# Three attention stages: exponentials two head groups ahead of the copy of transposed probabilities, with four probability buffers

**Profile.** How to read it: one execution, slowest core, us unless ns; L and a number is a source line. 1 busy time by engine, 2 the same in 40 slices (tenths; PEclk the granted TensorE clock), 3 DMA queues, 4 the chain that set the end, 5 groups by cost and what they waited for, 6 DMA issues and landing times. The chain is left out here.

```text
span 1307.1 us, 27071 instructions
## 1 busy us (share of the span) xinstructions
PE 930.4 (71%) x8079; PEld 711.0 (54%) x8079; DVE 830.5 (64%) x2193; ACT 708.8 (54%) x2761; POOL 379.5 (29%) x806
## 2 busy tenths in 40 slices
PE   3999999974300000479995999999999878777663
PEld 3777777753200000468874777777777635444462
DVE  4455554545999778875554666666666536787635
ACT  2776766745300000222226989889998636777633
POOL 2133333322600100230000244545444334555400
PEclk8999999986755555589997999999999767999987
DMA  6400000001312230100000000000000000000001
GB/s 161 112 2 0 0 0 0 1 1 44 27 24 33 34 64 0 57 9 1 0 0 1 2 2 0 0 0 0 0 0 2 2 0 2 0 0 0 1 1 32
DMA packets 29850, 20.09 MB, mean 15 GB/s; under 512 B 6960, under 2 KB 28352, under 8 KB 29552
## 3 DMA queue, kind: packets, MB, share of 16 engines
q1 hardware_dynamic: 27648, 17.22, 6.8%
q10 hardware_dynamic: 2144, 2.18, 0.6%
HBM read 15.18 MB, written 4.21 MB: 15 GB/s over the span
## 5 line engine op out<-in xcount | busy, mean ns | idle before, releaser
L413 ACT ACTIVATE plain_prob<-plain_psc,plain_negmax 128x128 f32<-128x128 f32 x512 | 183.4, 397 | 0.0
L963 PE MATMUL dtw_hi_bank<-const_f_sb,dtw_enter 16*128 16x16 f32 x2 | 0.6, 366 | 180.3 <-PEq L908 180.3
L413 ACT ACTIVATION_READ_ACCUMULATOR plain_prob<-plain_psc,plain_negmax 128x1 f32 x512 | 122.1, 238 | 0.0
L451 DVE TENSOR_REDUCE plain_negmax<-plain_psc 128x4 f32<-128x512 f32 x128 | 87.8, 686 | 38.5 <-PE plain_psc L270 38.3
L628 ACT ACT_TABLE_LOAD x3 | 3.8, 1283 | 195.0 <-PEq L960 183.6
L963 PEld LDWEIGHTS dtw_hi_bank<-const_f_sb,dtw_enter 16*128 16x128 f32 x2 | 0.5, 306 | 180.4 <-issue 180.4
L333 PE MATMUL plain_ppt<-const_f_sb,plain_prob 128*128 128x128 f32 x512 | 79.6, 279 | 23.9 <-DVE plain_prob L443 23.5
L413 ACT ACTIVATE rope_prob<-rope_psc,rope_negmax 128x128 f32<-128x128 f32 x256 | 90.5, 378 | 5.5 <-DVE rope_negmax L451 5.5
L443 DVE TENSOR_TENSOR plain_prob<-plain_prob,plain_share 128x512 f32<-128x512 f32 x128 | 88.8, 694 | 4.4
L413 ACT ACTIVATE causal_prob<-causal_psc,causal_negmax 128x128 f32<-128x128 f32 x256 | 90.6, 378 | 1.6 <-DVE causal_negmax L451 1.6
L425 ACT ACTIVATE plain_probT<-plain_ppt 128x512 f32<-128x512 f32 x128 | 78.7, 615 | 23.4 <-PE plain_ppt L333 22.7
(11 more groups left out here) (388 smaller groups left out, 2645.2 us busy)
## 6 DMA issues: line engine op xcount, KB each, us to landing
raw_L_attn_w_qkv<-in_L_attn_w_qkv_dram SPq DMA_DIRECT2D x3, 512.0 KB, 11.3
w_L_ffn_c_fc<-in_L_ffn_c_fc_dram SPq DMA_DIRECT2D x1, 1536.0 KB, 7.2
w_L_attn_w_qkv<-in_L_attn_w_qkv_dram SPq DMA_DIRECT2D x1, 1536.0 KB, 6.2
dist_dram<-dtw_a SPq DMA_DIRECT2D x4, 256.0 KB, 2.3
out_dram<-x_all SPq DMA_DIRECT2D x1, 1024.0 KB, 5.1
cost_dram<-dtw_cost SPq DMA_DIRECT2D x3, 258.0 KB, 4.0
dtw_here<-cost_dram SPq DMA_DIRECT2D x3, 258.0 KB
dtw_above<-cost_dram SPq DMA_DIRECT2D x3, 258.0 KB
```

The costliest lines, as they stand in the source:

```text
L413: ins = act.activation(prob[ge % 2][:, n * P:(n + 1) * P], psc[ge % 4][:, n * P:(n + 1) * P], ACT.Exp, bias=negmax[:, ge % 4, n:n + 1], ac ...
L451: dve.tensor_reduce(negmax[:, gm % 4, :], psc[gm % 4][:, :].rearrange("p (h k) -> p h k", h=4), AX.X, ALU.max, negate=True).then_inc(max_r ...
L963: pe.matmul(hi_bank[:, 0:NB], enter[:, :], consts["ident"][0:NB, 0:NB], start=True, stop=True).then_inc(hi_made, 1)
```

**Starting point.**

| what | value |
|---|---|
| median of three runs | 1306.47 us (1304.64 to 1307.22) |
| profiled execution, its own time | 1308.84 us |
| its span, first to last instruction | 1307.1 us |
| busy, share of the span | TensorE 71%, VectorE 64%, ScalarE 54%, GpSimd 29% |
| exponentials run, causal | 37.7 to 278.5 us |
| exponentials run, plain | 707.8 to 1037.6 us |
| exponentials run, rope | 1064.6 to 1233.1 us |

**Computes.**

```python
dots = jnp.einsum('bhnd,bhmd->bhnm', q, k) * scale      # causal: masked above the diagonal
attn = jax.nn.softmax(dots, axis=-1)
out = jnp.einsum('bhnm,bhmd->bhnd', attn, v)
out = jnp.transpose(out, (0, 2, 1, 3)).reshape(b, n, HEADS * DIM_HEAD)
out = out @ w_out + b_out                               # plain: then a layer norm with gamma, beta
...
x = _layernorm(x + attention(x))
```

**Change tried.** ScalarE's exponentials run two groups ahead of its copy of transposed probabilities instead of one, into four probability buffers instead of two. VectorE normalises group t+1 and reduces group t+3 in slot t, and TensorE makes the scores of groups t+4 and t+5. To have the projections ready in time, the items of rope and causal get other slots and offsets; those of plain stay. In rope, keys and values get a semaphore each, and GpSimd prepares the keys one batch earlier.

```diff
     if rope:
-        ITEMS = [("q0", 1, 1), ("y", 2, -1), ("xt", 3, 2)]
+        ITEMS = [("xt", 0, 2), ("q0", 1, 2), ("y", 2, -1)]
     elif G == 4:
-        ITEMS = [("q0", 0, 1), ("k0", 0, 1), ("v0", 1, 1), ("q1", 1, 1), ("y", 2, -1),
-                 ("k1", 3, 1), ("v1", 3, 1), ("xt", 3, 2)]
+        ITEMS = [("q1", 0, 1), ("k1", 1, 1), ("v0", 1, 1), ("xt", 1, 2), ("y", 2, -1),
+                 ("q0", 3, 2), ("k0", 3, 2), ("v1", 3, 1)]
...
-        prob = pair("prob", [P, SPAN])
+        prob = [sb(f"prob{i}", [P, SPAN]) for i in range(4)]
...
TensorE:
-                        bs = b + (g + 2) // G
+                        bs = b + (g + 4) // G
                         if g % 2 == 0 and exists(bs):
-                            score_pair(bs, (g + 2) % G, (p + (g + 2) // G) % 2, t + 2)
+                            score_pair(bs, (g + 4) % G, (p + (g + 4) // G) % 2, t + 4)
...
ScalarE:
-                        be, ge = b + (g + 1) // G, (g + 1) % G
+                        be, ge = b + (g + 2) // G, (g + 2) % G
                         if exists(be):
-                            wait(act, max_ready, t + 2)
-                            wait(act, prob_turned, t)
+                            wait(act, max_ready, t + 3)
+                            wait(act, prob_turned, t - 1)
                             for n in range(4):
-                                ins = act.activation(prob[ge % 2][:, n * P:(n + 1) * P],
+                                ins = act.activation(prob[ge % 4][:, n * P:(n + 1) * P],
...
VectorE:
-                        if exists(b):
-                            wait(dve, prob_ready, t + 1)
+                        bn = b + (g + 1) // G
+                        if exists(bn):
+                            gn = (g + 1) % G
+                            wait(dve, prob_ready, t + 2)
...
-                        bm = b + (g + 2) // G
+                        bm = b + (g + 3) // G
                         if exists(bm):
-                            gm = (g + 2) % G
-                            wait(dve, scores_made, t + 3)
-                            wait(dve, prob_ready, t - 1)
+                            gm = (g + 3) % G
+                            wait(dve, scores_made, t + 4)
+                            wait(dve, prob_ready, t)
...
GpSimd:
+                    if rope and exists(b + 2):
+                        wait_alone(pool, scores_made, (b + 1) * G, pool_spare)
+                        pool.tensor_tensor(kT[p][:, :, :],
+                                           consts["kT_all"][:, bass.ds((b + 2) * P, P)]
...
+                            .then_inc(k_ready, 1)
                     if rope and exists(b + 1):
                         wait_alone(pool, pv_made, b * G, pool_spare)
-                        pool.tensor_tensor(kT[q][:, :, :],
-                                           consts["kT_all"][:, bass.ds((b + 1) * P, P)]
...
                         pool.tensor_copy(v[q][:, :, 0:dh],
...
-                                         .rearrange("p (h d) -> p h d", d=dh)).then_inc(kv_ready, 1)
+                                         .rearrange("p (h d) -> p h d", d=dh)).then_inc(v_ready, 1)
```

More of the change, by code:

```diff
@@ L184, in attention_stage @@
         xin_ready = sem("xin_ready")
-        kv_ready = sem("kv_ready")
+        k_ready = sem("k_ready")
+        v_ready = sem("v_ready")
         zeros_ready = sem("zeros_ready")
@@ L247, in score_pair @@
                         wait(pe, moved["q0"], b + 1)
-                        wait(pe, kv_ready if rope else moved["k0"], b + 1)
+                        wait(pe, k_ready if rope else moved["k0"], b + 1)
                     elif g == G // 2 and not rope:
@@ L333, in body @@
                                 mm = pe.transpose(ppt[:, n * P:(n + 1) * P],
-                                                  prob[g % 2][:, n * P:(n + 1) * P],
+                                                  prob[g % 4][:, n * P:(n + 1) * P],
                                                   consts["ident"])
@@ L340, in body @@
                             if rope and gv == 0:
-                                wait(pe, kv_ready, bv + 1)
+                                wait(pe, v_ready, bv + 1)
                                 wait(pe, zeros_ready, 2)
@@ L436, in body @@
                         t = b * G + g
-                        if exists(b):
-                            wait(dve, prob_ready, t + 1)
[L440 to L443, removed]
+                        bn = b + (g + 1) // G
+                        if exists(bn):
+                            gn = (g + 1) % G
+                            wait(dve, prob_ready, t + 2)
+                            dve.reciprocal(share[:, gn % 4, :], total[:, gn % 4, :]).then_inc(share_ready, 1)
+                            wait(dve, share_ready, t + 2)
+                            pr = prob[gn % 4][:, :].rearrange("p (h k) -> p h k", h=4)
+                            dve.tensor_tensor(pr, pr, spread(share[:, gn % 4, :], [P, 4, P]), op=ALU.mult)\
                                .then_inc(norm_ready, 1)
-                        bm = b + (g + 2) // G
+                        bm = b + (g + 3) // G
                         if exists(bm):
-                            gm = (g + 2) % G
-                            wait(dve, scores_made, t + 3)
-                            wait(dve, prob_ready, t - 1)
+                            gm = (g + 3) % G
+                            wait(dve, scores_made, t + 4)
+                            wait(dve, prob_ready, t)
                             dve.tensor_reduce(negmax[:, gm % 4, :],
@@ L545, in body @@
                                            op=ALU.subtract).then_inc(parts_ready, 1)
+                    if rope and exists(b + 2):
+                        wait_alone(pool, scores_made, (b + 1) * G, pool_spare)
+                        pool.tensor_tensor(kT[p][:, :, :],
+                                           consts["kT_all"][:, bass.ds((b + 2) * P, P)]
+                                           .rearrange("p (o k) -> p o k", o=1).broadcast_to([P, 4, P]),
+                                           spread(consts["block_of"], [P, 4, P]), op=ALU.mult)\
+                            .then_inc(k_ready, 1)
                     if rope and exists(b + 1):
@@ L549, in body @@
                         wait_alone(pool, pv_made, b * G, pool_spare)
-                        pool.tensor_tensor(kT[q][:, :, :],
-                                           consts["kT_all"][:, bass.ds((b + 1) * P, P)]
-                                           .rearrange("p (o k) -> p o k", o=1).broadcast_to([P, 4, P]),
-                                           spread(consts["block_of"], [P, 4, P]), op=ALU.mult)
                         pool.tensor_copy(v[q][:, :, 0:dh],
                                          consts["v_all"][:, bass.ds((b + 1) * P, P)]
-                                         .rearrange("p (h d) -> p h d", d=dh)).then_inc(kv_ready, 1)
+                                         .rearrange("p (h d) -> p h d", d=dh)).then_inc(v_ready, 1)
                     if exists(b) and kind != "plain":
```

**Predicted.** TensorE was taken to pace causal, waits for normalised probabilities to cost plain, and a loop through GpSimd's copied input to bound rope. Terms -3 - 15 + 12, about -6 us, gave 1300 us, range 1285 to 1317 us.

**Effect.** The kernel now needs 0.72% more time.

Over 11 runs of each kernel the median went from 1306.15 to 1314.36 us; the ratio is 1.0072 with a 95% interval of 1.0051 to 1.0092. The forecast was 1300 us and faster. The runs after scatter from 1311.10 to 1327.69 us, those before from 1304.64 to 1310.97 us. The time goes with TensorE's mean granted clock: among the runs after, the longest has 0.832 and the two shortest 0.848 and 0.850.

The account below looks back on a forecast made before the run.

Parts of the forecast that it names:

- Causal: Causal stage: TensorE already sets the pace, busy 32.45 of 33 us; shorter fill and one smaller bank stall, about -3 us.
- Plain: Plain stage: most of TensorE's 23.5 us wait for VectorE's normalisation goes, -15 us; the rest stays in transpose-bank copy waits.
- The slack that the argument gave ScalarE: Plain stage: ScalarE has slack, so most of TensorE's 23.5 us normalisation wait can go; part of the -15 us.
- Rope: Rope stage: input transpose in slot 0 stalls TensorE about 2.5 us; loop 11.6 us instead of 10.3, net +11.6 us.
- 4.1 us of matmuls: Rope loop: estimated matmul time back to the next output product, added to 7.5 us from product to copied input.
- 4 us at the ends: Rope's first and last batches, outside the loop: faster without the normalisation waits, about -4 us against +15.6 us.
- The strongest way to the other side: Rope loop 12.2 us a batch, plain returning only 7 us: about 1316 us; slower by over 0.2% had chance 0.28.

**Why the prediction was wrong: it priced the stall and not the clock that falls with it.**

**Main cause.** The change gains 27 us in the plain stage and loses 35 us in the rope stage. The loss comes from one item: the transpose of rope's input was moved from slot 3 to slot 0, ahead of the probability transposes in TensorE's in-order program, while the input is copied by GpSimd only after it has normalised the batch two back. In twelve rounds TensorE stands idle waiting for that copy, 2.6 us on average and 3.0 us at most, and then runs its next matmuls at a lower clock: over rope the mean granted clock fell from 0.89 to 0.71. With the wait taken away (GpSimd normalises later, all else as changed) the kernel took 1256.4 us, against 1314.4 with the wait; with that slot alone moved in the kernel before it took 1374.9 us, against 1308.1.

**Causal: about nothing, as argued.** The argument was that TensorE is busy there nearly all the time, so that an earlier softmax has little to remove; -3 us were written down. The stretch up to plain's first exponential changed by -0.5 us. That is no gain that can be told from none: the first exponential of plain came between 706.6 and 709.2 us in four kernels with the change of causal, and at 707.8 and 709.6 us in two without it.

**Plain: right in kind, too small.** The argument was that TensorE waits 23.5 us for the normalised probabilities and that the extra group of lookahead removes most of it; 15 us were counted, on the ground that waits for the copy out of the single transpose bank would keep the rest. They kept only 4.2 us, with 2.4 us more for exponentials. From plain's first to rope's first exponential the time fell by 26.9 us, and with rope put back wholly the kernel took 1280.6 us, 27.5 less than the kernel before beside it. It came to more than the waits because TensorE's busy time in the stage fell too, from 307.4 to 298.6 us, while its idle time fell from 23.6 to 5.4 us. Two parts of the fall in busy time can be read: from 740 to 980 us, at a clock of 1.00 in both, TensorE spent 91.1 ns of busy time for each matmul before and 89.4 ns after (226.02 us for 2480, 239.94 us for 2683), and in the last rounds of plain the clock before fell to 0.69 (1020 to 1030 us), which it did not after (1.00 up to 1011 us). Why the matmuls of the steady rounds cost less was not taken apart. The slack that the argument gave ScalarE was small: it was busy for 295.7 of 331 us before (89%) and for 96% of the stage after, with TensorE at 98%.

**Rope: the wait was foreseen, the clock behind it left out.** This is the step that failed. The prediction followed the loop from the output product through GpSimd's normalisation to the copied input, 7.5 us, and added an estimated 4.1 us of matmuls back to the next product: 11.6 us instead of 10.3 in twelve batches, less 4 us at the ends, so +11.6 us for the stage. The 4.1 us took the matmuls behind the wait to be as fast as in the traced round of the kernel before. In a round of the changed kernel (1151.82 to 1164.93 us) the first part did take 7.5 us, but the way back took 5.6 us, 4.6 us of it at a granted clock of 0.50; the twelve rounds averaged 13.7 us. With the stall filled by matmuls that nothing reads, the clock was 1.00 in these rounds, the way back took 4.0 us, and rope's exponentials spanned 179.1 us, 10.6 us more than the 168.5 before. Without the idle matmuls the same stall let the clock fall to 0.71, and the span was 203.7 us: 24.6 us more, for the clock.

That the 10.6 us come so near to the +11.6 is partly luck. With the stall filled the twelve rounds took 12.0 us each, which makes 21 us over the 10.3 and not 15.6, and the rest of the stage gave back 10 us and not 4.

Put together from the spans of rope's exponentials: all of rope's change without the stall, GpSimd normalising later, gains 29.6 us (168.5 to 138.9), the stall at full clock takes 40.2 (138.9 to 179.1), the clock takes 24.6 (179.1 to 203.7); 35.2 us are lost. The prediction counted no gain in rope but the 4 us at the ends. How much of the 29.6 us is the lookahead's and how much the later normalisation's is not shown.

The Trainium skill, "TensorE: Matmul & The Clock Gate", section "HAM oscillation — how this bites in real kernels", describes this pattern for a loop that waits for DMA: a kernel that lets TensorE wait in every round can drop to the lower clock each time and start every next burst cold. The trace agrees, for a wait on GpSimd: the granted clock was 0.67 and 0.58 from the ends of two successive waits of rope to the next output product, with 0.50 for 3 us and 4.6 us of them, where the kernel before held 1.00 in its later rounds (1120 to 1220 us).

**The sum.** Forecast -3 - 15 + 12 = -6 us; in the profiled executions it was -0.5 - 26.9 + 35.2 + 2.4 = +10.2 us, and +8.2 us in the medians. The last 2.4 us lie behind rope and were not looked into. That 1314.4 us still lies within the 1285 to 1317 us given is luck: rope lost 24 us more than counted, and plain gained 12 us more. The strongest way to the other side that the prediction named, a loop of 12.2 us and a gain of only 7 us in plain, at about 1316 us, met the time with the wrong reason: 12.2 us is near the loop without the clock (12.0), the clock made it 13.7, and plain gave more, not less.

**What to carry to other kernels.**

When an item moves forward in an in-order program, look up what produces its input and where that producer stands in its own round; a few hundred nanoseconds of copy can hang behind a whole normalisation. Price an idle stretch that TensorE meets in every round twice, as the wait and as the matmuls behind it at the lower clock: here the second part was 24.6 us beside 40.2. Of the cures that were run for the wait, the best was an order on the producer's side: GpSimd copied before it normalised, and the kernel went to 0.962 of the time before, against 0.979 with rope put back and 0.990 with the wait filled.

**What was not expected of the hardware.**

TensorE's share of busy time did not tell the clock. Late in rope it was busy 78% of the time before the change (77.87 of 100 us) and 77% after (108.03 of 140 us), with granted clocks of 1.00 and 0.71. The rows show one thing that differed: in the traced round before (1138.65 to 1148.93 us) the idle time lay in pieces of up to 1.06 us; after, one piece of 2.6 us on average stood in each of twelve rounds. No run changed the length of the pieces at an equal busy share, so it is not shown that this alone decides. Part of the equal share is the clock itself, since slow matmuls count as busy for longer (four transposes took 1.06 us at the lower clock and 0.60 to 0.66 us at the higher). And adding 60 idle matmuls, 120 instructions in the trace, to the changed kernel shortened it by about 20 us.
